# The last norm's statistics inside the mixing, the cosine projection behind the sine inverse, and other moves in a pipelined four-layer kernel

## What was changed

- VectorE: the statistics of the last norm (`token_stats("ffn1")`) are taken inside the mixing of the second half of the channels, ahead of the last mixing operation, and no longer behind it.
- TensorE: sine projection, two expansions, sine inverse, and only then the cosine projection; the expansion 3 and three tiles of the cosine inverse now stand between `rest(15)` and `rest(16)`. The sine inverse waits for all four differences, since it writes PB, from which the mixing reads. ScalarE's list follows, and the copy of the cosine projection comes behind the expansions 0 and 1.
- ScalarE: the gate's tanh is moved from behind expansion 5 to ahead of it.
- GpSimd: five of the six pairs are built in the pass before and the sixth at the start of the pass. The first two start after the third mixing result, no longer the fourth, and the third waits for the sums of the sine side.
- VectorE's last addition of a finished image goes from behind the scaling of the projections to behind the group norm, and its store goes behind two of SyncE's moves.

Leading spaces are cut in the diff.

```diff
@@ -38,7 +38,7 @@
 EDGE = (QROWS + 2) * XW + PAD
 TAPROWS = 3 + K5 + 3
 CONV_STEPS = PAIRS * K5
-WSLOTS = 6
+WSLOTS, AHEAD = 6, 5
 ASLOTS = 3
 UNITS = 2 * (NB - 1) + 1
 FIRST = (0, 1, 2, 3, 8)
@@ -398,14 +398,15 @@
     if a:
         move_rows(2)
-    if store:
-        sp.wait_ge(ready["ffn1_out"], at["ffn1_out"] + 1)
-        sp.dma_start(out[bass.ds(i - 3, 1)].rearrange("o c t -> (o c) t"), xw[:]).then_inc(ready["stored"], 16)
     if a:
         if b:
             sp.wait_ge(ready["pw"], at["pw"] + 2)
         move_sums(0)
         move_rows(4)
+    if store:
+        sp.wait_ge(ready["ffn1_out"], at["ffn1_out"] + 1)
+        sp.dma_start(out[bass.ds(i - 3, 1)].rearrange("o c t -> (o c) t"), xw[:]).then_inc(ready["stored"], 16)
+    if a:
         move_sums(1)
     if a and nxt:
         sp.wait_ge(ready["expand"], at["expand"] + UNITS - len(FIRST))
@@ -418,7 +419,7 @@
     if nxt:
         sp.wait_ge(ready["kern"], at["kern"] + EXPERTS)
         if a:
-            sp.wait_ge(ready["matrices"], at["matrices"] + PAIRS - WSLOTS)
+            sp.wait_ge(ready["matrices"], at["matrices"] + PAIRS - AHEAD)
         for s in range(RIN):
             f0 = (RIN - 1 - s) * K5
             sp.dma_start(kerg[s::RIN, :, :], kernp[:, :, f0:f0 + ROUT * K5]).then_inc(ready["kerg"], 16)
@@ -478,10 +479,10 @@
             if dx == 0:
                 if nth and p in (0, 4):
                     pe.wait_ge(ready[f"rows_moved{p // 4}"], at[f"rows_moved{p // 4}"])
-                if nth and p < WSLOTS:
-                    pe.wait_ge(ready["first_matrices"], at["first_matrices"] - WSLOTS + p + 1)
-                if p >= WSLOTS:
-                    pe.wait_ge(ready["matrices"], at["matrices"] + p - WSLOTS + 1)
+                if nth and p < AHEAD:
+                    pe.wait_ge(ready["first_matrices"], at["first_matrices"] - AHEAD + p + 1)
+                if p >= AHEAD:
+                    pe.wait_ge(ready["matrices"], at["matrices"] + p - AHEAD + 1)
                 if p % 2 == 0:
                     free("C", q)
                 if p in (8, 16):
@@ -810,21 +811,24 @@
     rest(13)
     conv(CONV_STEPS)
     rest(14)
-    if b:
-
-        for part in (1, 0):
-            pe.wait_ge(ready["mixed"], at["mixed"] + 4 - part)
-            for k, (k0, fn) in enumerate(FTILES):
-                for half_c in (0, 1):
-                    m = pe.matmul(PC[0:fn, part, k * C:(k + 1) * C],
-                                  spec[:, 4 + part, half_c, k0:k0 + fn], cst["f_w2"][:, half_c, :],
-                                  start=(half_c == 0), stop=(half_c == 1))
-            m.then_inc(ready["projected"], 1)
-
-    def inverse(part, js):
+    def filter_out(part):
         if not b:
             return
+        pe.wait_ge(ready["mixed"], at["mixed"] + 4 - part)
+        for k, (k0, fn) in enumerate(FTILES):
+            for half_c in (0, 1):
+                m = pe.matmul(PC[0:fn, part, k * C:(k + 1) * C],
+                              spec[:, 4 + part, half_c, k0:k0 + fn], cst["f_w2"][:, half_c, :],
+                              start=(half_c == 0), stop=(half_c == 1))
+        m.then_inc(ready["projected"], 1)
+
+    def inverse(part, js):
+
+        if not b:
+            return
+        if part == 1:
+            pe.wait_ge(ready["differences"], at["differences"] + 4)
         pe.wait_ge(ready["U"], at["U"] + 2 - part)
         for j in js:
             fn = FTILES[j][1]
@@ -833,12 +837,14 @@
         if js[-1] == NFT - 1:
             m.then_inc(ready["inverse"], 1)
+    filter_out(1)
     expand((0, 1))
     inverse(1, range(NFT))
-    inverse(0, (0,))
-    expand((2, 3))
+    filter_out(0)
+    expand((2,))
     rest(15)
-    inverse(0, (1, 2))
+    expand((3,))
+    inverse(0, (0, 1, 2))
     rest(16)
     rest(17)
     inverse(0, (3,))
@@ -976,9 +982,9 @@
     silu_conv((NB - 1,))
     keep("C", (0,))
     gate(0)
-    keep("E", (4, 5))
+    keep("E", (4,))
     gate(1)
-    keep("E", (6, 7))
+    keep("E", (5, 6, 7))
     if store:
         if nth:
             act.wait_ge(ready["ffn1_y"], at["ffn1_y"])
@@ -1098,18 +1104,24 @@
     else:
         rest(12)
         keep("C", (8,))
-    if b:
-        for part in (1, 0):
+
+    def filter_out(part):
+
+        if b:
             act.wait_ge(ready["projected"], at["projected"] + 2 - part)
             A(U[:, part * NFT:(part + 1) * NFT, :], PC[0:FT, part, 0:NFT * C].rearrange("p (k c) -> p k c", c=C),
               ACT.Identity).then_inc(ready["U"], 1)
+
+    filter_out(1)
     rest(14)
     keep("E", (0, 1))
+    filter_out(0)
     if b:
         act.wait_ge(ready["inverse"], at["inverse"] + 1)
         A(odd_k[1], PB[0:C, 1, NEV:2 * NEV], ACT.Identity, scale=bnf[:, 0, 0:1]).then_inc(ready["odd_k"], 1)
-    keep("E", (2, 3))
+    keep("E", (2,))
     rest(15)
+    keep("E", (3,))
     rest(16)
     rest(17)
     if b:
@@ -1241,13 +1253,14 @@
     def rest(k):
         if not c:
             return
-        if k in (6, 14):
-            tag = "la" if k == 6 else "ffn1"
-            token_stats(tag, PD, st2, mv2)
-            shift_tokens(tag, mv2, r2[:], nm2[:])
-            if k == 6:
-                layer1_out()
-            scale_tokens(tag, xt2, PD, r2[:], nm2[:], tiles=4 if k == 6 else 8)
+        if k == 6:
+            token_stats("la", PD, st2, mv2)
+            shift_tokens("la", mv2, r2[:], nm2[:])
+            layer1_out()
+            scale_tokens("la", xt2, PD, r2[:], nm2[:])
+        elif k == 14:
+            shift_tokens("ffn1", mv2, r2[:], nm2[:])
+            scale_tokens("ffn1", xt2, PD, r2[:], nm2[:], tiles=8)
         elif k in (2, 3, 4, 16, 17, 18):
             l, n = (0, k - 2) if k < 16 else (1, k - 16)
             dve.wait_ge(ready[f"ffn{l}_h16"], at[f"ffn{l}_h16"] + n + 1)
@@ -1270,12 +1283,6 @@
         token_stats("ffn0", PD, st2, mv2)
     excite()
     scale_projections()
-    if store:
-
-        dve.wait_ge(ready["ffn1_y16"], at["ffn1_y16"] + 1)
-        dve.tensor_scalar(y16[:], y16[:], b2q[1][:, 0:1], None, ALU.add).then_inc(ready["ffn1_yb"], 1)
-        dve.wait_ge(ready["ffn1_yb"], at["ffn1_yb"] + 1)
-        dve.tensor_tensor(xw[:], xw[:], y16[:], ALU.add).then_inc(ready["ffn1_out"], 1)
     layer0_out(0)
     if b:
@@ -1304,6 +1311,12 @@
         dve.tensor_scalar(gs[:, 3:4], gm[:, 0:1], gs[:, 2:3], -1.0, ALU.mult, ALU.mult).then_inc(ready["gn_step"], 1)
         dve.wait_ge(ready["gn_step"], at["gn_step"] + 4)
         dve.tensor_scalar(v[:], x1[:], gs[:, 2:3], gs[:, 3:4], ALU.mult, ALU.add).then_inc(ready["gn_out"], 1)
+    if store:
+
+        dve.wait_ge(ready["ffn1_y16"], at["ffn1_y16"] + 1)
+        dve.tensor_scalar(y16[:], y16[:], b2q[1][:, 0:1], None, ALU.add).then_inc(ready["ffn1_yb"], 1)
+        dve.wait_ge(ready["ffn1_yb"], at["ffn1_yb"] + 1)
+        dve.tensor_tensor(xw[:], xw[:], y16[:], ALU.add).then_inc(ready["ffn1_out"], 1)
     if b:
         dve.wait_ge(ready["v_turned"], at["v_turned"] + 1)
@@ -1423,11 +1436,15 @@
             dve.wait_ge(ready["mix_r"], at["mix_r"] + half_c + 1)
             dve.scalar_tensor_tensor(Q, imag, im, P, ALU.mult, ALU.add).then_inc(ready["sums"], 1)
             dve.scalar_tensor_tensor(D, imag, im, P, ALU.mult, ALU.subtract).then_inc(ready["differences"], 1)
+            if half_c == 1 and c:
+                token_stats("ffn1", PD, st2, mv2)
             dve.wait_ge(ready["differences"], at["differences"] + 2 * half_c + 2)
             dve.wait_ge(ready["rectified"], at["rectified"] + 2 * half_c + 2)
             dve.scalar_tensor_tensor(spec[:, 4, half_c, :], D, 0.0, Q, ALU.min, ALU.subtract).then_inc(ready["mixed"], 1)
     else:
         rest(13)
+        if c:
+            token_stats("ffn1", PD, st2, mv2)
     rest(14)
     def unfold(part):
@@ -1473,13 +1490,17 @@
                 if p == 0:
                     gp.wait_ge(ready["kerg"], at["kerg"] + 16 * RIN)
                     if b:
-                        gp.wait_ge(ready["mixed"], at["mixed"] + 4)
+                        gp.wait_ge(ready["mixed"], at["mixed"] + 3)
+                if p == 2 and b:
+                    gp.wait_ge(ready["sides"], at["sides"] + 3)
                 if p == 3 and a:
                     gp.wait_ge(ready["wpw"], at["wpw"] + EXPERTS)
                 if a:
                     gp.wait_ge(ready["conv_pe"], at["conv_pe"] + PAIRS - WSLOTS + 1 + p)
-            else:
+            elif p >= WSLOTS:
                 gp.wait_ge(ready["conv_pe"], at["conv_pe"] + p - WSLOTS + 1)
+            elif nth:
+                gp.wait_ge(ready["conv_pe"], at["conv_pe"])
             for t in (0, 1):
                 n, g = divmod(2 * p + t, 8)
                 taps = kerg[:, NB * g + n, :].rearrange("p (r d) -> p d r", r=ROUT)
@@ -1490,7 +1511,7 @@
     if a and b:
         gp.wait_ge(ready["wps"], at["wps"] + 1)
-    matrices(range(WSLOTS, 8))
+    matrices(range(AHEAD, 8))
     if a:
         if b:
             gp.wait_ge(ready["l0_out"], at["l0_out"] + 2)
@@ -1512,7 +1533,7 @@
```

(6 more changed lines are left out.)

## The computation

```python
x = _L0_conv_ref(x, ...)             # expand 96->576, SiLU, 5x5 depthwise with kernels mixed
                                     # per image by a router, SiLU, squeeze-excite gate, project, + x
x = x + _L1_conv_ref(_gn(x), ...)    # group norm; top-8 cosine attention in a 7x7 window + layer
                                     # norm, two small dense layers
t = _to_tokens(x)
t = t + _L2_attn_ref(_ln_t(t), ...)  # relu(dense), real FFT over 784 tokens, per-channel complex
                                     # mix with relu, inverse FFT (real part), dense
t = t + _L2_ffn_ref(_ln_t(t), ...)   # operands rounded to fp8e5, sums to fp16
t = t + _L3_attn_ref(_ln_t(t), ...)  # linear attention, 6 heads
t = t + _L3_ffn_ref(_ln_t(t), ...)   # as L2_ffn
x = _from_tokens(t, x)
```

## The kernel as it stood

| what | before |
|---|---|
| median of 3 runs | 6609.43 us (6603.54 to 6613.01) |
| the profiled execution | 6598.47 us, its span 6596.4 us |
| TensorE matmuls (PE) busy | 6265.0 us, 95% of the span |
| VectorE (DVE) busy | 4390.2 us, 67% |
| ScalarE (ACT) busy | 3614.3 us, 55% |
| GpSimd (POOL) busy | 2423.5 us, 37% |
| granted TensorE clock, mean | 0.982 |

### Profiler output for the unedited kernel

The page is one execution under the profiler, slowest core; times in us unless marked ns, Lnnn a source line. Parts: engine busy times, 40 slices in busy tenths (PEclk is TensorE's granted clock), DMA queues, the critical chain, the costliest instruction groups (busy, mean ns, idle before and its releaser), DMA issues. The chain is left out here.

```text
span 6596.4 us, 130244 instructions
## 1 busy us (share of the span) xinstructions
PE 6265.0 (95%) x47744; PEld 4326.6 (66%) x47744; DVE 4390.2 (67%) x14119; ACT 3614.3 (55%) x8525; POOL 2423.5 (37%) x2576
## 2 busy tenths in 40 slices
PE   4899999999999999999989999999999999999986
PEld 3666666666666666666666666666666666666664
DVE  1567666676667667667666676676677666666664
ACT  2455555555555555555555555555555555555553
POOL 3333343343343343343333433433433333333420
PEclk9999999999999999999999999999999999999996
DMA  4232332332332332332332332332332332333320
GB/s 100 50 75 60 69 79 60 69 79 60 69 79 60 69 79 60 69 79 60 69 73 55 77 75 56 77 76 55 77 77 54 77 73 58 77 67 63 78 44 6
DMA packets 775593, 443.58 MB, mean 67 GB/s; under 512 B 383985, under 2 KB 762115, under 8 KB 774946
## 3 DMA queue, kind: packets, MB, share of 16 engines
q1 hardware_dynamic: 774946, 435.15, 31.3%
HBM read 23.76 MB, written 19.27 MB: 7 GB/s over the span
## 5 line engine op out<-in xcount | busy, mean ns | idle before, releaser
L1486 POOL TENSOR_TENSOR wmat<-c_diag,kerg 128x320 f32<-128x320 f32 x2304 | 2073.9, 933 | 2643.5 <-issue 1230.4
L491 PE MATMUL PA<-hR,wmat 128*64 128x196 f32 x23040 | 2203.9, 335 | 75.8 <-PEq L1517 59.2
L491 PEld LDWEIGHTS PA<-hR,wmat 128*64 128x64 f32 x23040 | 1539.5, 136 | 696.9 <-issue 426.2
L554 PE MATMUL PB<-accC,wps 128*96 128x448 f32 (+3 forms) x1280 | 477.5, 515 | 16.0 <-DVE wps L1163 16.0
L871 ACT ACTIVATE accR<-PA 128x392 f32<-128x392 f32 x576 | 286.0, 497 | 335.9 <-PE PA L491 326.6
L520 PE MATMUL PA<-xcur,c_exp_w 96*128 96x392 f32 x1024 | 432.2, 538 | 7.6 <-ACT h1p L881 1.3
L881 ACT ACTIVATE h1p<-PA,bn 128x392 f32<-128x392 f32 x512 | 338.4, 677 | 175.6 <-PE PA L520 169.4
L1505 POOL TENSOR_TENSOR v<-enh,x 96x784 f32<-96x784 f32 x64 | 120.1, 1877 | 787.5 <-DVE enh L1380 787.5
L937 ACT ACTIVATE room<-PD 128x784 f16<-128x784 f32 x320 | 262.8, 821 | 256.2 <-PE PD L458 256.2
L1342 DVE TENSOR_TENSOR big<-PC,c_mask 112x308 f32<-112x308 f32 (+2 forms) x448 | 200.4, 447 | 304.2 <-PE PC L699 304.2
L554 PEld LDWEIGHTS PB<-accC,wps 128*96 128x96 f32 (+1 forms) x1280 | 192.0, 165 | 307.0 <-issue 207.9
(11 more groups left out here) (229 smaller groups left out, 11340.7 us busy)
## 6 DMA issues: line engine op xcount, KB each, us to landing
hR<-h1p SPq DMA_DIRECT2D x1024, 106.0 KB, 2.3
hR<-h1p SPq DMA_DIRECT2D x512, 212.0 KB, 4.9
accC<-accR SPq DMA_DIRECT2D x512, 196.0 KB, 3.5
hR<-h1x SPq DMA_DIRECT2D x512, 53.0 KB, 4.5
kerg<-kernp SPq DMA_DIRECT2D x512, 50.0 KB, 2.4
xcur<-in_x SPq DMA_DIRECT2D x64, 294.0 KB, 5.1
out_dram<-xw SPq DMA_DIRECT2D x64, 294.0 KB, 6.3
accC<-accR SPq DMA_DIRECT2D x128, 98.0 KB, 2.6
```

Of the source, the lines that this page charges most:

```text
L491: ins = pe.matmul(PA[64 * t:64 * t + 64, bank("C", q), p % 2 * CW:(p % 2 + 1) * CW], wmat[:, p % WSLOTS, t, dx].rearrange("p c r -> p (c r ...
L554: m = pe.matmul(PB[0:C, r, 0:ACOL[r]], wps[0:kept, n, :], data, start=(n == 0), stop=(n == NB - 1))
L1486: m = gp.tensor_tensor(wmat[:, p % WSLOTS, t], cst["diag"][:].unsqueeze(1).unsqueeze(3).to_broadcast([128, K5, GC, ROUT]), taps.unsqueeze( ...
```

## On the chip

The edit hardly moved the run time (-0.4%).

The kernel took 6579.4 us (median of 5 runs, 6577.7 to 6581.1) against 6609.4 us before (6603.5 to 6613.0): ratio 0.996, interval 0.9949 to 0.9971. That is 0.4% or 30 us faster. The profiled execution after had a span of 6576.3 us, 20.1 us less than the one of before.

A forecast was written before the change was run, and what follows sets the result against it. TensorE was taken to bound the kernel. 0.3 to 0.5 us at the gate plus 0.3 to 0.5 us at the pass's end, about 0.8 us times 62, is 50 us: 6560 us, 8 in 10 between 6515 and 6612 us.

The forecast's parts named there:

- TensorE bounds the kernel: Matmuls are busy for 95% of the span; a microsecond off waits at a pass's turn comes back about 62 times.
- The end of the pass: Statistics ahead of the last mixing operation start ScalarE's root and first copy earlier: 0.3 to 0.5 us a pass.
- The gate: At the projection's wait: earlier tanh and GpSimd's end finish scaling before the last expansion; 0.3 to 0.5 us a pass.
- GpSimd's pairs beside the mixing and the casts: Third pair beside the last feed-forward's casts, first two beside the mixing; cost read from a bias addition of 0.88 us.
- The moved addition: VectorE's last addition of a finished image falls into an idle stretch of VectorE and gives nothing.
- The way to slower: Late fourth mixing result stalls TensorE at cosine projection, pairs stretch casts: 0.5 us a pass, 6640 us; slower, chance 0.13.

## Looking back

### Why the prediction was right, and where it missed

Faster was forecast, at 6560 us within 6515 to 6612; the kernel took 6579.4 us, 30 us less than before where 50 us were forecast. At full clock the change gives 1.07 us a pass, some 66 us. What makes the outcome so much smaller is TensorE's clock: it falls at the squeeze-excite gate, at the start of a pass, in 43 of 58 steady passes after the change and in 8 before, which takes 56 us back. The forecast had no such step. That the number still lies close to it is in part luck: the gain at full clock was forecast too small, and 30 us is itself on the high side. Two later series of the kernel before had medians of 6599.5 and 6600.4 us, and against these the change brings 20 to 21 us.

- *TensorE bounds the kernel, and what is taken off its waits at the turn of a pass counts once a pass.* Right at full clock: such a pass went from 98.85 to 97.79 us, 1.07 us less where 0.8 were forecast. Times 58 that is 62 us.
- *The clock.* The sum took TensorE's clock as it was. This is the step that missed, and the main cause of the size of the outcome: in 43 of 58 steady passes after the change the granted clock falls to 0.50 for 3.4 us or twice that, right where the expansions of the gate run, and such a pass takes 99.09 us or more, longer than before. The 58 passes sum to 5741.6 us in place of 5747.5. Shown by the kernel with more columns in the two sparse matmul groups ahead of the expansions (48 in place of 1, and 128 in place of 96): the clock falls in no steady pass, all but two of them take 98.0 us, and it takes 6523.0 us, 56 us less. The same columns in the kernel before give 6590.7 us, and its eight falls go too, at a pass of 98.87 us in place of 98.85. With these columns in both, the change is thus worth 67.6 us. In four kernels with them, whose passes take 98.0, 98.4, 98.9 and 99.3 us, no steady pass falls; in all four with the narrow ones some do.
- *The end of the pass, 0.3 to 0.5 us, by the statistics ahead of the last mixing operation.* The mechanism is right, the size 0.54 us. With the statistics back behind the mixing, and the wider columns, a pass at full clock took 1.33 us longer, 99.33 us. That is more than the 0.87 us that the whole change brings with these columns: in the new order TensorE waits 1.00 us for ScalarE's first copy then, and GpSimd's pairs hold the mixing operation ahead of the statistics, 1.14 us in place of 0.57.
- *The gate, 0.3 to 0.5 us, by the earlier tanh and GpSimd's earlier end.* 0.46 us measured, and 0.07 us more behind the projection's start, which no step of the forecast had. Either part does it: with the tanh back in its old place the full-clock pass grew by only 0.08 us, since the scaling took 0.66 us without GpSimd beside it; with GpSimd's pairs back the scaling took 1.20 us, and the projection still started 2.46 us after the expansions, where it was 2.93 before the change.
- *GpSimd's pairs beside the mixing and the casts cost something.* The effect is there, but no wait of TensorE comes of it. The last mixing operation takes 1.13 us in place of 0.57 and delays nothing; the first bias at the casts takes 0.47 in place of 0.42. The price was read from a bias that took 0.88 us beside GpSimd, twice what it should need, and that was read rightly: alone it takes 0.41. Once the statistics are early, the new place even brings 0.40 us a pass: with the pairs back in the old order, which then meets the norm's shift (0.91 us in place of 0.15), the kernel with more columns took 6559.7 us in place of 6523.0.
- *The moved addition gives nothing.* It ends no wait of TensorE in the trace; it wasn't tried alone.
- *The way to slower.* The fourth mixing result does come late, but its cosine projection starts without a wait, and the casts aren't stretched. It didn't happen.

Of the 20 us between the two profiled spans 6 lie in the 58 steady passes. The other 14 lie in the first two passes, the last ones and the loop's turn, where the clock falls in both kernels and a pass takes 100 to 115 us; what they consist of stays open. The median of before is also 11 us above its profiled execution, and its later runs spread from 6591 to 6629 us, with a mean clock of 0.984 in the fastest and 0.975 in the slowest.

What stays open is which passes fall. With matmuls added in the middle of the pass, some 40 us ahead of the gate, which lengthen it by 1.05 us, 16 passes fell in place of 43, and the kernel took 6620.6 us. So the order around the gate isn't enough to make the clock fall; the time from one gate to the next plays a part, and no run here says how. Why so few passes of the kernel before fell isn't shown either, nor which of the two groups ahead of the expansions matters. The falls as such aren't made by the early tanh: with it put back, 45 passes fell.

### What to carry to other kernels

When a wait is taken off a TensorE-bound loop, compare the loop's turns one by one and not only the total: where the same turn has two lengths, and the same matmul group takes 3.84 us in one and 2.62 us in the other without a wait, look at the granted clock there. Groups of matmuls with one or few columns ahead of it are a place to look; here, more columns in them cost 0.2 us a pass and gave 1.2 us back. And two changes that each remove the same wait don't add up, while others are worth something only together, as the early statistics and the moves around them: time them apart, with the clock held.

### What the runs showed of the hardware

- The granted clock fell to 0.50 at the gate although TensorE was busy for all of the 3.30 and the 1.30 us ahead by the profile's count. Ten matmul instructions of one column, 0.43 us to the next group, and ten of 96 columns stand there and are counted as busy. With 48 and 128 columns in their place the clock fell in no steady pass, with the narrow ones in 43 of 58. So a stretch that the profile counts as fully busy can be followed by a fall.
- A fall lasted 3.4 us or 6.8 us in the steady passes and cost 1.3 us and about 3.0 us (passes of 97.79, 99.09 and 100.78 us).
- VectorE's shift over 98x8 values took 0.15 us alone, 0.91 us where it began 0.02 us behind one of GpSimd's multiplications (0.88 us each), and 0.17 us where it met them 2.54 us after their start; the scaling of the projections 0.66 us alone and 1.11 to 1.20 us beside them.
